# Ten of sixteen token tiles finished in the seventh patch group, the transformer's loads moved into the patch stage, and own rows for empty edge slots

### What does this kernel compute?

```python
x = img.reshape(B, 3, GRID, P, GRID, P)                   # B = 128, P = 32
x = x.transpose(0, 2, 4, 1, 3, 5).reshape(B, 16, 3072)
x = _ln(x, ln_p1_g, ln_p1_b) @ W_patch + b_patch          # 64 features
x = _ln(x, ln_p2_g, ln_p2_b)
x = concatenate([cls, x], axis=1) + pos                   # 17 tokens an image
...                                                       # 4 transformer layers
h = concatenate([x, txt], axis=1)                         # 49 tokens an image
h = h + attention(_layernorm(h))
# graph attention over edges src -> dst (random node numbers; those of
# node 6272 and above do not exist in the batch's 128 * 49 nodes and are clamped)
e = leaky_relu(a_src[src] + a_dst[dst])
agg = segment_sum(h[src] * softmax_by_dst(e), dst)
scores = _layernorm(agg).reshape(M, HEADS, EXPERTS).mean(1)
out = sum over the top 2 experts of weight * (gelu(x @ W1 + b1) @ W2 + b2)
```

### What was edited?

- TensorE turns the first ten token tiles (`EARLY = 10`) at the start of the seventh patch group, the other six after the eighth. VectorE finishes the ten tiles behind the sort, ahead of the counting; the six behind the 48 sure rounds, ahead of the remaining rounds.
- The last two additions of the epilogue become one, with a sum made beforehand.
- The transformer's masks, weight loads and the reading back of the tokens are in the patch part. For room, buffers that are dead by then are shared: five slices of one arena.
- TensorE runs filler products (`keep_busy`) after the turns, in each body of the remaining rounds and at the transformer's start.
- Empty edge slots get the number of their partition's first node as source, by one more VectorE operation over 2048 columns.

```diff
@@ embed_and_sort, sync
+            sync.wait_ge(edge_prep, EDGE_PREP)
+            for to, source in vit_loads:
+                sync.dma_start(to, source).then_inc(vit_in, 16)
-            sync.wait_ge(out_ready, 1)
-            for t in range(PT):
-                ...
+            for part, some in enumerate(parts):
+                sync.wait_ge(out_ready, part + 1)
+                for t in some:
+                    images = slice(t * (128 // NP), (t + 1) * (128 // NP))
+                    sync.dma_start(tok_view[images, 1:NV, :], y2[:, t, :]).then_inc(stored, 16)
             sync.wait_ge(stored, 16 * (1 + PT))
             sync.wait_ge(tail_in, 16)
+            sync.wait_ge(padded, 1)
+            full = B // 7
+            sync.dma_start(X[:, 0:full, :], tokens[0:full * VT].rearrange("(n p) d -> p n d", p=VT))\
+                .then_inc(tokens_in, 16)
+            sync.dma_start(X[0:B * NV - full * VT, full, :], tokens[full * VT:B * NV]).then_inc(tokens_in, 16)
+            sync.wait_ge(tokens_in, 32)
+            sync.wait_ge(vit_in, 16 * len(vit_loads))
@@ embed_and_sort, tensor
+            def turn(some):
+
+                for t in some:
+                    last = pe.transpose(turned[:, t, 0:WN], accT[:, t * 128:(t + 1) * 128], ident[:])
+                last.then_inc(turned_ready, 1)
+
+            def keep_busy(count):
+
+                for _ in range(count):
+                    pe.matmul(aux[0:VT].rearrange("p n d -> p (n d)"), vit_consts[2][:], vit_consts[3][:, 0:3 * D],
+                              start=True, stop=True, skip_group_check=True)
...
-            group(NG // 2 - 1, 0)
+            group(NG // 2 - 1, 0, early=parts[0])
...
-            for t in range(PT):
-                last = pe.transpose(turned[:, t, 0:WN], accT[:, t * 128:(t + 1) * 128], ident[:])
-            last.then_inc(turned_ready, 1)
-
+            turn(parts[1])
+
+            pe.wait_ge(vit_masks, 2)
+            pe.wait_ge(w_here, 2)
+            pe.wait_ge(cls_done, 1)
+            keep_busy(40)
             pe.wait_ge(count_set, 2)
...
+                keep_busy(3)
             edge_rounds(pe, left - SURE * HB, rest, rounds=ROUNDS, together=TOGETHER)
@@ embed_and_sort, vector
+            def finish_tokens(part):
+
+                some = parts[part]
+                at, m = slice(some[0], some[-1] + 1), len(some)
+                mean, var, rstd, tot = (stat[:, n, at] for n in range(4))
+                a, b = y[:, at, :], y2[:, at, :]
+                dve.wait_ge(turned_ready, part + 1)
+                ch.step(dve.tensor_scalar(mean, turned[:, at, D], 1.0 / PD, None, ALU.mult))
...
+                dve.tensor_tensor(b, a, spread(shift[:], 1, m), ALU.add).then_inc(out_ready, 1)
+
+            finish_tokens(0)
...
+            finish_tokens(1)
             edge_rounds(dve, left - SURE * HB, rest, rounds=ROUNDS, together=TOGETHER)
-            mean, var, rstd, tot = (stat[:, n, :] for n in range(4))
-            ch = Chain(dve, chain_sem, EPI, 0)
...
@@ run_vit: masks, loads and their waits go; tensor
+            keep_busy(psQ, 4)
             turn_weights(0)
@@ fuse_and_expert
+            pool.iota(own_row[:], pattern=[[0, 1]], base=0, channel_multiplier=NF,
+                      allow_small_or_imprecise_dtypes=True).then_inc(fixed_set, 1)
...
                 if g == DECODE + 3:
+                    dve.wait_ge(fixed_set, 5)
+                    d_chain.step(dve.tensor_scalar(own_row[:], own_row[:], 1.0 / NO_TOKEN, None, ALU.mult))
                     d_chain.step(dve.tensor_scalar(empty[:], keys_sorted[:], 0.0, NO_TOKEN, ALU.is_le, ALU.mult))
                 if g == DECODE + 4:
+                    d_chain.step(dve.scalar_tensor_tensor(source[:, 0:COLS], empty[:], own_row[:, 0:1], source[:, 0:COLS],
+                                                          ALU.mult, ALU.add))
```

More of the change, by code:

```diff
@@ L10 @@
+import math
 from contextlib import ExitStack
@@ L161, in embed_and_sort @@
 def embed_and_sort(nc, x, ln1_g, ln1_b, W, b_patch, ln2_g, ln2_b, cls, pos, tokens, edge_index, keys_sorted,
-                   count_i, last_counts, tail):
+                   count_i, last_counts, shared, vit_consts, vit_loads, X, tail):
     GI = 16
@@ L170, in embed_and_sort @@
     PREP = 4
-    EPI = 12
+    EARLY = 10
     JC = 8
@@ L187, in embed_and_sort @@
         sq_col = [sb(f"sq_col{s}", [K, JC, GP]) for s in two]
-        w_raw = sb("w_raw", [K, PATCH, D])
+        taps = lambda t: t[0:K, :].rearrange("p (n d) -> p n d", d=D)
+        w_raw, w_bias = taps(shared[0]), taps(shared[1])
         w_ext = sb("w_ext", [K, PATCH, WN])
-        w_bias = sb("w_bias", [K, PATCH, D])
         g_in = sb("g_in", [K, PATCH])
@@ L205, in embed_and_sort @@
         accT = sb("accT", [WN, NG * GP])
-        y = sb("y_e", [128, PT, D])
-        y2 = sb("y2_e", [128, PT, D])
+        y, y2 = (shared[0][:, n * PT * D:(n + 1) * PT * D].rearrange("p (t d) -> p t d", d=D) for n in range(2))
+        shift = sb("shift_e", [128, D])
         acc = [ps(f"acc_e{s}", [WN, 512]) for s in two]
@@ L210, in embed_and_sort @@
         aux = ps("aux_e", [128, 3, D])
-        src = sb("src", [128, COLS], I32)
+        src = shared[2][:].bitcast(I32)
         dst = sb("dst", [128, COLS], I32)
-        clamped = sb("clamped", [128, COLS])
-        keys = sb("keys", [128, COLS])
+        clamped, keys = shared[4], shared[3]
         img_i = sb("img_i", [128, COLS], I32)
@@ L255, in embed_and_sort @@
         tail_in = sem("e_tail_in")
+        vit_in = sem("e_vit_in")
+        vit_set = sem("e_vit_set")
+        vit_masks = sem("e_vit_masks")
+        padded = sem("e_padded")
+        tokens_in = sem("e_tokens_in")
         edges_in = sem("p_edges_in")
@@ L274, in embed_and_sort @@
         PIX_DMAS = CH * GRID
+        parts = (range(EARLY), range(EARLY, PT))
+        N_VIT_SET = 10 + 2 + 2
         @block.sync
@@ L299, in _ @@
                 load(g, g % 2)
+            sync.wait_ge(w_ready, 2)
             sync.wait_ge(cls_done, 1)
@@ L326, in _ @@
             pool.wait_ge(consts_set, 2)
+            maskL, maskR, mask_left, mask_right, ident_v, half_v = vit_consts
+            n = block_masks(pool, vit_set, 7, NV, maskL[:], maskR[:])
+            n = identity(pool, vit_set, n, ident_v[:])
+            pool.memset(half_v[:], -0.5).then_inc(vit_set, 1)
+            pool.wait_ge(vit_set, n + 1)
+            pool.sem_inc(vit_set, 1)
             pool.wait_ge(counted, 2)
@@ L329, in _ @@
                 .then_inc(count_max, 1)
-            for n in range(2):
-                pool.wait_ge(var_ready, n + 1)
-                pool.tensor_tensor(stat[:, 2, :], stat[:, 1, :], half[:], ALU.pow).then_inc(rstd_ready, 1)
+            pool.wait_ge(w_ready, 2)
+            pool.memset(X[:, B // 7:, :], 0.0).then_inc(padded, 1)
+            for part, some in enumerate(parts):
+                at = slice(some[0], some[-1] + 1)
+                for n in range(2):
+                    pool.wait_ge(var_ready, 2 * part + n + 1)
+                    pool.tensor_tensor(stat[:, 2, at], stat[:, 1, at], half[:, at], ALU.pow).then_inc(rstd_ready, 1)
         @block.scalar
@@ L381, in count_edges, with group @@
                 last.then_inc(hot_used[q], 1)
-            def group(m, s, first_count=None):
+            def turn(some):
[6 more added lines that the diff above has]
+                              start=True, stop=True, skip_group_check=True)
+            def group(m, s, first_count=None, early=None):
                 wait_apart(pe, acc_read[s], m + 1, passed)
@@ L387, in group @@
                 for c in range(NC):
-                    slot, turn = c % 2, (2 * m + s) * (NC // 2) + c // 2
+                    if early and c == 0:
+                        turn(early)
+                    slot, use = c % 2, (2 * m + s) * (NC // 2) + c // 2
                     for n in range(2 * JC):
@@ L391, in group @@
                         if n == 0:
-                            wait_apart(pe, col_ready[slot], turn + 1, passed)
+                            wait_apart(pe, col_ready[slot], use + 1, passed)
                         if n == JC:
-                            wait_apart(pe, sq_ready[slot], turn + 1, passed)
+                            wait_apart(pe, sq_ready[slot], use + 1, passed)
                         if n < JC:
@@ L405, in group @@
                             if c == NC - 1:
-                                pe.wait_ge(sq_used[slot], turn + 1)
+                                pe.wait_ge(sq_used[slot], use + 1)
                                 pe.sem_inc(acc_ready[s], 1)
@@ L543, in _ @@
                 dve.sem_inc(hot_used[s], 1)
+            maskL, maskR, mask_left, mask_right = vit_consts[0:4]
+            dve.wait_ge(vit_set, N_VIT_SET)
+            dve.tensor_copy(mask_left[:], maskL[:, 0, :]).then_inc(vit_masks, 1)
+            dve.tensor_copy(mask_right[:], maskR[:].rearrange("p h t -> p (h t)")).then_inc(vit_masks, 1)
+            ch = Steps(dve, chain_sem)
```

(126 more changed lines are left out.)

17 lines of the change are left out of this document (removed).

### Where does the old version spend its time?

How to read it: one execution, slowest core, us unless ns; L and a number is a source line. 1 busy time by engine, 2 the same in 40 slices (tenths; PEclk the granted TensorE clock), 3 DMA queues, 4 the chain that set the end, 5 groups by cost and what they waited for, 6 DMA issues and landing times. The chain is left out here.

```text
span 1750.5 us, 24120 instructions
## 1 busy us (share of the span) xinstructions
PE 1227.4 (70%) x8041; PEld 876.3 (50%) x8042; DVE 1013.8 (58%) x1972; ACT 731.8 (42%) x1304; POOL 414.5 (24%) x464
## 2 busy tenths in 40 slices
PE   2999999608899999999499993455545555555540
PEld 1655568407677777777367762333333333333330
DVE  6999927623666666666357755335344444444448
ACT  3999993000566666575146642122121121222210
POOL 0000000020010011010122215454445555544510
PEclk9999999655999999999599995777677777766775
DMA  9566540022000000000022225000000000000310
GB/s 200 86 108 109 86 64 1 1 48 48 1 1 1 1 1 1 1 1 6 22 55 55 54 60 213 8 8 7 7 8 8 8 8 8 8 6 7 8 3 37
DMA packets 107155, 59.63 MB, mean 34 GB/s; under 512 B 43922, under 2 KB 105698, under 8 KB 106338
## 3 DMA queue, kind: packets, MB, share of 16 engines
q1 hardware_dynamic: 95580, 51.57, 14.3%
q0 software_dynamic: 10496, 4.72, 3.2%
q10 hardware_dynamic: 998, 2.28, 0.4%
HBM read 46.95 MB, written 12.63 MB: 34 GB/s over the span
## 5 line engine op out<-in xcount | busy, mean ns | idle before, releaser
L1819 PE MATMUL psum_r<-spread_val,hot_f 128*128 128x320 f32 x640 | 267.9, 574 | 226.6 <-DVE spread_val L1975 133.6
L1718 POOL DMA_INDIRECT gathered<-src_table,node x328 | 313.2, 955 | 302.6 <-DVE psum_r L1970 198.5
L1819 PEld LDWEIGHTS psum_r<-spread_val,hot_f 128*128 128x128 f32 x640 | 151.7, 249 | 296.4 <-issue 275.3
L1748 ACT ACTIVATE hot_f<-hot_b 128x1024 f32<-128x1024 bf16 x41 | 83.5, 2035 | 464.4 <-remote 415.5
L1951 DVE TENSOR_TENSOR picked<-psum_r,hot_tok_r 128x512 f32<-128x512 f32 x41 | 28.4, 692 | 278.2 <-remote 273.3
L782 POOL TENSOR_TENSOR stat_v<-stat_v,half_v 119x4 f32<-119x4 f32 x45 | 45.3, 1007 | 428.5 <-DVE stat_v L1061 428.5
L396 PE MATMUL acc_e<-by_col,w_ext 96*66 96x256 f32 x512 | 123.2, 387 | 25.9 <-ACT by_col L354 25.5
L354 ACT ACTIVATE by_col<-pix 96x2048 f32<-96x2048 f32 x32 | 124.9, 3902 | 32.4 <-DMA pix<-in_x_dram 27.2
L357 ACT ACTIVATE sq_col<-pix 96x2048 f32<-96x2048 f32 x32 | 125.0, 3907 | 4.8 <-PE acc_e L399 4.8
L399 PE MATMUL acc_e<-sq_col,pick_sq 96*66 96x256 f32 x512 | 120.5, 381 | 2.1 <-ACT sq_col L357 1.1
L1975 DVE TENSOR_TENSOR spread_val<-hot_tok_r,psum_r 128x1280 f32<-128x1280 f32 x80 | 116.5, 1486 | 8.0 <-remote 8.0
(11 more groups left out here) (409 smaller groups left out, 2450.4 us busy)
## 6 DMA issues: line engine op xcount, KB each, us to landing
pix<-in_x_dram SPq DMA_DIRECT2D x96, 256.0 KB
expert_out<-eo_f SPq DMA_DIRECT2D x16, 392.0 KB
eo_m<-expert_out SPq DMA_DIRECT2D x1, 6272.0 KB
gathered<-src_table,node POOLq DMA_INDIRECT x328
hidden<-H SPq DMA_DIRECT2D x16, 98.0 KB
hid<-hidden SPq DMA_DIRECT2D x1, 1568.0 KB
dst<-in_L_ffn_edge_index_dram ACTq DMA_DIRECT2D x1, 1024.0 KB
src<-in_L_ffn_edge_index_dram ACTq DMA_DIRECT2D x1, 1024.0 KB
```

The costliest lines, as they stand in the source:

```text
L1718: pool.indirect_dma_start(gathered[n][:, k, :], None, src_table, bass.IndirectOffsetOnAxis(ap=node[n][:, k:k + 1].bitcast(U32), axis=0))\
L1748: act.activation(hot_f[n][:], hot_b[n][:].rearrange("p i k -> p k i"), ACT.Copy).then_inc(cast, 1)
L1819: last = pe.matmul(psum[:, bass.ds(place, WIN * TF)], hot, spread_val[s][:, base:base + WIN * TF], start=False, stop=False, skip_group_che ...
```

### How fast was the old version?

| what | value |
|---|---|
| median of three runs | 1750.73 us |
| the profiled execution's own time | 1752.23 us |
| its span in the trace | 1750.5 us |
| TensorE busy | 1227.4 us (70%) |
| VectorE busy | 1013.8 us (58%) |
| ScalarE busy | 731.8 us (42%) |
| GpSimd busy | 414.5 us (24%) |
| mean granted TensorE clock | 0.829 of full speed |

### Faster or slower?

Change in run time: -2.3%.

The changed kernel takes 0.977 of the time of the kernel before (95% interval 0.9733 to 0.9806): on 1749.77 us, the median of the kernel before in the same twelve runs, that is 40 us less (34 to 47). The medians of all twelve runs of each, 1763.99 us for the changed kernel and 1749.77, are the other way round, because nine runs of the changed kernel, at a mean granted TensorE clock of 0.781 to 0.817 against 0.840 to 0.842 in its other three, and three runs of the kernel before were longer, and the ratio leaves these out. The profiled execution of the changed kernel took 1784.79 us. Set beside a second chip's runs of the kernel before, the changed kernel gave 0.9729 (0.9653 to 0.9805), with medians of all runs of 1698.98 and 1737.36 us.

What follows compares the result with a forecast made beforehand. The prediction took a serial tail between patch stage and transformer as the bound, with TensorE nearly idle. From 1750.7 us, minus 39 for the tail, plus 2 for filler and added operation, minus 1 for gathers: about 1713, range 1702 to 1726.

Steps and rivals of the forecast that it cites:

- That the gap between the parts is a serial tail, and 39 us of it go.: Between patch stage and transformer: a serial tail; weights first scaled near 355 instead of 394.76, 39 us less.
- That ten tiles fit into VectorE's idle time, and that the other six cost 9 us, so that the counting loops are left at 351.: Token finishing: ten tiles, 13 us, fit in 26.90 us idle; six add 9 us, counting ends at 351, not 342.
- That fillers and the added operation cost 2 us.: Counting rounds and expert stage: TensorE filler and one more long VectorE operation give back 2 us.
- That the gathers gain 1 us.: Last routing rounds: fewer slow packets to one row gain 1 us, as GpSimd's issue covers most of them.
- The way to the other side that was named: Patch part: loads queued ahead delay token stores and load to 375 or later, counting also slows; about 1756 us; slower 0.03.

### Why was the prediction right?

The main cause of the measured gain is the shortened way between two parts of the program: from the copy of the last patch group's sums to the first scaling of the transformer's weights it took 81.4 us before and 41.4 us after (41.2 in a second trace of the changed kernel). These 40.0 us are as much as the whole measured gain: a ratio of 0.977 on 1749.77 us is 40 us (34 to 47). Behind that point the transformer is as long as before, 477.6 us against 476.8. The expert part behind it was 69 us longer in that one trace, for a lower clock; in the second trace it took 187.5 us against 182.9.

The forecast was 1713 us from 1750.73, a gain of 38, made of four terms.

- **That the gap between the parts is a serial tail, and 39 us of it go.** Right: the first scaling came 41.8 us earlier in the trace, 1.8 of them because the patch groups themselves ended earlier in that execution. Three runs show the pieces, each with one piece put back. With the weight loads issued in the transformer's part again, the distance grew from 41.4 to 61.9 us; with all sixteen tiles finished after the last patch group, to 52.3; with the last six finished behind the counting loops instead of ahead of them, so that stores and reading back had nothing to hide under, to 52.6. That is 20.5, 10.9 and 11.2 us, 42.6 together for a shortening of 40.0; pieces put back one at a time need not add up. The largest piece is the loads, which waited for no result of the patch part. The masks, moved along with them, were not on the way: in the kernel before, VectorE had its masks by 380.7 us and then waited 14.04 us for the last load.
- **That ten tiles fit into VectorE's idle time, and that the other six cost 9 us, so that the counting loops are left at 351.** Right: ten took 13.5 us out of 26.90 idle, six took 9.1, and VectorE's first operation behind the loops came at 351.44. The last one-hot ended at 343.90 instead of 336.62, in an execution that was 1.8 us ahead, so 9.0 later. (Of the 20.7 us that the forecast calls VectorE's work on sixteen tiles, 5.0 are waits for GpSimd.)
- **That fillers and the added operation cost 2 us.** About right as a sum. Without the fillers the distance was 41.5 us and the time the same within the noise, so they cost nothing that was measured. The operation for the own rows takes 2.34 us of VectorE in the expert part, and that part took 184.9 us in a run with it and 182.9 in one without.
- **That the gathers gain 1 us.** No gain was seen. The own rows did quiet the transfers, from a share of 0.60 to under 0.10 in the last rounds. But with the empty slots fetching row 0 again the routing took 602.4 us from the first gather to the last logit, and 602.5 to 608.0 with own rows on the same chip. The forecast had it that GpSimd's issue covers most of the slow packets; here it left nothing uncovered that the runs resolve. GpSimd issues eight gathers in about 10 us a round, and it waits for VectorE's use of a buffer (179.6 us in all with row 0), while VectorE waited 3.5 us for gathered rows. The kernel with row 0 ran at 0.9783 of the time before (0.9706 to 0.9861), so the gain is there without this part of the change. The two stretches from which the forecast read fewer gathers, 53 and 16, are 100 and 50 us long; the transfer shares stand beside 0.53 and 0.32 gathers a microsecond.

So the traces give 40 us from the way between the parts, less about 2 for the added operation, where the forecast had 39, less 2, and 1 more for the gathers. The measured ratio is too wide to tell these apart.

The way to the other side that was named, loads in one queue delaying the stores, came only where it did no harm. The ten early stores, their tiles done at 236.28, were issued at 252.66, behind the loads; with the loads put back they were issued at 236.32. The six late ones are issued at 321.94, 0.03 us after the tokens are done, the loads having gone out between 231 and 253 us. Issuing the loads this early is what the Trainium skill recommends in "DMA: Bandwidth & Descriptors", section "Rules for kernel authors": issue a transfer early, compute, and wait for it late, so that its fixed cost overlaps. The trace agrees, with 20.5 us for the loads alone.

What the forecast did not see is the clock. In one execution of the changed kernel the expert part took 252.1 us instead of 187.5, because TensorE's clock was halved in it, and this 65 us outweighs the gain. The three runs with a piece put back met a falling clock too. By their ratios to the kernel before, 1.0001 (0.9921 to 1.0081) with the loads put back, 0.9952 (0.9863 to 1.0042) with all tiles late and 0.9929 (0.9824 to 1.0034) with six behind the loops, they lost about 38, 29 and 25 us against the 0.9783 with row 0 on the same chip, more than the 20.5, 10.9 and 11.2 us of the distance. Their traces show where much of the rest lies, outside the distance: the expert part took 202.0 and 200.4 us with the loads and the six tiles put back, against 182.9 with row 0, and with all tiles late the last patch group ended 25.6 us later, each time with the clock down to 0.50. So the distances show what each piece is worth on this way, and the times alone do not. Whether the order of the work makes such a fall of the clock likelier, no run shows.

### What carries over to other kernels?

A gap between two parts of a program is a chain of its own: list what runs in it one after another (last results, stores, barrier, loads, first use) and ask of each what it waits for. Loads of constants wait for nothing but buffer space, and issuing them early, into buffers that share the room of dead ones, bought 20 us here; finishing six tiles ahead of a loop that doesn't need them, and not behind it, hid their way through memory, 11 us, with no work removed. A high transfer share with few bytes (0.60 at 8 GB/s here) points to slow packets, but whether they cost time is shown by who waits for them, and here it was 3.5 us in 600. And a time that moves more than the stretch that was changed calls for a look at the granted clock of the other stretches.

### What did the runs show of the hardware?

The granted clock fell while TensorE was busy all the time. Windows of the expert part in the first trace of the changed kernel:

```profile
910.00:920.00 10.00, 10.00 (x83) 7.58 (x81) 7.62 (x16) 6.41 (x10) 2.17 (x2) 1.00 0.22 56
920.00:930.00 10.00, 10.00 (x72) 7.50 (x70) 8.97 (x21) 5.09 (x8) 2.17 (x2) 0.84 0.19 51
930.00:940.00 10.00, 10.00 (x51) 8.19 (x51) 5.89 (x17) 3.44 (x5) 2.17 (x2) 0.50 0.11 26
...
830.60:1082.70 252.10, 241.96 (x1308) 177.66 (x1308) 125.21 (x327) 95.47 (x140) 38.43 (x44) 0.68 0.17 42
```

TensorE had been busy for 10.00 of every 10 us since 850, at 2.4 GHz; between 920 and 930 the grant falls to 0.50, that is 1.2 GHz, and stays there for the rest of the part, with TensorE busy to about 1070. The part took 252.1 us; at a mean of 0.98 the same part took 182.9 us in the kernel before. Where the clock fell later, near 1000 us, as in the runs with the loads put back and with six tiles behind the counting, the part took 202.0 and 200.4 us. In the run with all tiles late it fell in another place: from 250 us to the end of the patch groups it was 0.50 with TensorE busy for 10.00 of every 10 us, after the same products over the 20 us ahead of it as in the second trace of the changed kernel, which stayed at 1.00, and the last patch group ended 25.6 us later. The Trainium skill, in "TensorE: Matmul & The Clock Gate", section "What's actually happening", has the lower level follow an idle array; these rows show it behind 70 us of an array that was never idle. What makes the clock fall in some executions and not in others, and whether a kernel with less rest before the expert part meets it more often, was not tried and stays open.

With row 0 for the empty slots of all partitions the last gathers filled 0.60 of the transfer engines' time for 8 GB/s, against 0.05 to 0.09 at 6 to 9 GB/s with a row for each partition, at the same pace of the rounds (602.4 us for all of them against 602.5).
